# Low parts of the weighed values on VectorE instead of GpSimd, with a new order of turns and of the attention step

## The chip, the cores and the metric

One Trainium2 chip, all 8 cores, each with a share of the tokens. The metric is the device time of the slowest core in microseconds. The kernel before takes 537.98 us (median of 3 runs, 537.0 to 538.1).

## The reference

Local attention with a window of two tokens to each side over the normalised rows, added to the input; then an expert layer, again over normalised rows, added to that. Cut to what matters:

```python
x = x + attention(layernorm(x))                      # 2 x 4096 tokens of 256, window of 5 tokens
inputs = layernorm(x)
xn = batch_norm(inputs)                              # statistics over all 8192 tokens
q = xn @ w_q.T                                       # 2 halves x 8 heads x 128
sim = einsum(q, keys_p)                              # 64 scores for each half and head
scores, idx = top_k(sim, 8)
all_scores = scores[0][..., :, None] + scores[1][..., None, :]
sc, pk = top_k(all_scores, 8)                        # 8 pairs a head
indices = idx[0] * 64 + idx[1] at pk                 # of 4096 experts
hmid = sigmoid(sc) * gelu(inputs . down[indices])
x = x + sum(hmid * up[indices])
```

## The kernel before

Every core runs the attention over all windows it needs for the batch statistics, and the experts for its own 1024 tokens. All products of fp32 accuracy are made of three products of rounded parts: high by high, high by low, low by high. A low part is the value less its rounded high part, and so it costs an engine one subtraction.

*Attention.* 34 steps (`attention(half, par)` of each engine, step i) of two times 128 rows. PE projects (L734), transposes (L707), makes the values (L749), transposes the probabilities (L755), makes scores (L764) and the output (L774). ScalarE copies the transposed rows to their high part (L946) and to fp32 (L947), copies values (L952) and transposed probabilities (L956), normalises (L963), squares (L970) and makes the exponentials (L974). VectorE works through one list in order: low part of the rows (L1216), masked scores (L1224), aggregates (L1239), row maxima (L1243), epsilon (L1246), eight small root steps (L1114 to L1122), each waiting for the one before. `fill` puts other work between these steps: reciprocal (L1151), output (L1160), statistics of the input (L1175) and of the output (L1168). Then the bias (L1192), the counted scale (L1198) and the normalised output rows (L1204). GpSimd adds the bias (L600), sums (L622, L624) and takes low parts of the tables (L628). Sync's queue loads input rows and tables and stores rows and low parts of the tables.

*Crossing.* Batch statistics are summed by PE (L786) and finished by VectorE (L1288 to L1301). AHEAD = 7 hidden products (`hidden(d)`, L866: 12 matmuls, with low parts of the down table read back from memory into four buffers) go ahead of the first choice scores (`choice_scores`, L812). Sync's queue loads the low parts there and stores up_lo in turns with them.

*Experts.* All engines walk the same turns, from FIRST = -2, eight (TS) to a tile of 128 tokens; p = turn // 8, b = turn % 8. In a turn PE makes a hidden product of the group (two tiles), the gates of unit q (`gates`, L879, from one-hot rows and columns) and the sum of unit m (`add_up`, L848). VectorE weighs the hidden values with the gates (`weigh`, L1412), makes the one-hots (L1383) and gated columns (L1394) for two units ahead, and does one eighth of the choices of a tile (`choices`: best and named keys L1308 and L1314, pairs L1329, L1331, L1338, places L1344, keys L1351 and L1353, codes L1358 to L1365). ScalarE rounds the weighed values (`round_weights`, L1036), applies gelu (L1018), and every second tile takes the high part of a new group (`group_high`, L990) and scales it (`group_scaled`, L1005). GpSimd takes the low part of the weighed values (`split_weights`, L649) for tiles 0 to 5, from LAST = 6 on VectorE does (`split_last`, L1402). In GpSimd's form it waits also for the gated columns (`first_ready`). `add_up` waits for the low part, `gates` waits until the unit before is weighed, and the weighing waits for the gates.

What is in each turn is fixed by constants (SCORES_AT, INPUT_AT and others), so every engine's order is written out by hand, and data passes by semaphores alone.

Of the kernel before, what the change touches and what calls it, by code (L numbers as in the profile page):

```python
# [19 lines left out]
def window_attention_peer_kernel(  # L20
# [38 lines left out]
    NH = 8  # L59
# [19 lines left out]
    with ctx:  # L79
# [268 lines left out]
        wgt_split = sem("wgt_split")  # L348
        last_split = sem("last_split")
        y_done = sem("y_done")  # L350
# [37 lines left out]
        def hidden_at(turn):  # L388

            pieces = [(FIRST + (9 - FIRST) * k // (ST - AHEAD), AHEAD + k) for k in range(ST - AHEAD)]  # L390
            pieces += [(SECOND + (2 * ST - 8 - SECOND) * k // ST, ST + k) for k in range(ST)]
            pieces += [(ST * g - TS + 1 + k, ST * g + k) for g in range(2, GROUPS) for k in range(ST)]
            return [d for at, d in pieces if at == turn]

        def is_tile(t):
            return 0 <= t < TILES
# [16 lines left out]
        DOWN_AT = 3  # L413
        BEFORE_SUMS, AHEAD = 3, 7
        FIRST, SECOND = -2, 10
        SCORES_AT = 4
        INPUT_AT = 4
        SPREAD_AT, TANH_AT, PLACES_AT = 2, 3, 4
# [6 lines left out]
        def _(sp):  # L425
# [16 lines left out]
            def attention(half, par):  # L442
# [17 lines left out]
                if FOLD_AT - 9 <= i < FOLD_AT - 1 and (i - FOLD_AT) % 2:  # L460
                    u0 = UNITS // 4 * ((i - (FOLD_AT - 9)) // 2)
                    sp.dma_start(wquery_sb[:, u0:u0 + UNITS // 4, :],
                                 w_query.rearrange("(u p) n -> p u n", p=P)[:, u0:u0 + UNITS // 4, :]).then_inc(fold_in, 16)
                if i == OWN + 4:
                    for at in range(2):
                        last = stored(OWN - 1 - (OWN - 1 - at) % 2)
                        sp.wait_ge(x2_out[at], 16 * last)
                        sp.wait_ge(ln2_out[at], 16 * last)
                    load_choices(0)
                    load_choices(1)  # L470
# [59 lines left out]
            def experts(turn, p, b):  # L530
                for d in hidden_at(turn):
                    if d + 3 < ST * GROUPS:
                        load_down_lo(d + 3)
                k = AHEAD - 1 + turn - FIRST
                if k < ST:
                    store_up(k)
                if turn == 2 * TS - 3:
# [21 lines left out]
            for i in range(4):  # L559
                sp.wait_ge(down_out[i], 16 * ST // 4)  # L560
            for n in range(AHEAD + 3):
                if n >= 4:
                    store_up(n - 4)
                load_down_lo(n)
            turns(experts)
            store_tile(TILES - 1)
# [5 lines left out]
        def _(pool):  # L572
# [65 lines left out]
            def experts(turn, p, b):  # L638
                if is_tile(p) and b == SPLIT_AT:
                    split_gates(p, p % 2)  # L640
                if is_tile(p - 2) and p - 2 < LAST:
                    split_weights(TS * (p - 2) + b)

            def split_weights(m):

                wait(pool, wgt_rounded, m + 1)
                wait(pool, y_done, m - 1)
                wait(pool, first_ready, min(m + TS + 2, ST * GROUPS))
                g.tensor_tensor(wgt_lo[m % 2][:, :, :].rearrange("p x (b t) -> p x b t", b=TS), of_unit(m),  # L649
                                wgt_hi[m % 2].rearrange("p x (b t) -> p x b t", b=TS), ALU.subtract).then_inc(wgt_split, 1)  # L650

# [13 lines left out]
        def _(pe):  # L665
# [162 lines left out]
            def add_up(m):  # L828

                t, b = m // TS, m % TS  # L830
                if t >= LAST:
                    wait(pe, last_split, m - TS * LAST + 1)
                else:
                    wait(pe, wgt_split, m + 1)
                for n in (2 * b, 2 * b + 1):
# [76 lines left out]
        def _(act):  # L912
# [125 lines left out]
            def experts(turn, p, b):  # L1038
                if p % 2 == 0 and is_group(p // 2 + 1) and p > 0 and b == INPUT_AT:
                    group_high(p // 2 + 1)  # L1040
                    group_scaled(p // 2 + 1)
                if is_tile(p) and b == PLACES_AT:
# [3 lines left out]
                for d in hidden_at(turn):  # L1046
                    gelu(d)
                if is_tile(p) and b == CODES_AT:
                    copy_codes(p, p % 2)
                    if p == 0:  # L1050
                        group_high(1)
                        group_scaled(1)
# [45 lines left out]
        def _(dve):  # L1098
# [46 lines left out]
            def attention(half, par):  # L1145
                i = 2 * half + par
                fill = []

                def reciprocal():
                    wait(dve, p_ready, i - 1)  # L1150
                    v.reciprocal(rcp[:, :], rsum[par][:, :]).then_inc(rcp_ready, 1)  # L1151
# [26 lines left out]
                if is_step(i - 2):  # L1178
                    fill += [reciprocal, lambda: output(0), lambda: output(1)]
                if is_step(i + 3):  # L1180
                    fill += [lambda: xa_stats(0), lambda: xa_stats(1)]
                if is_step(i - 2):
# [5 lines left out]
                if is_step(i + 2) or is_step(i - 3):  # L1188
# [6 lines left out]
                    if is_step(n):  # L1195
                        if n == 0:
                            dve.wait_ge(late_in, 16 * 4)
                        v.tensor_scalar(rstd[par][:, NB:2 * NB], rstd_p[:, NB:2 * NB], counted_sb[:, n:n + 1], None,  # L1198
                                        ALU.mult).then_inc(counted_ready, 1)
                        dve.wait_ge(counted_ready, n + 1)  # L1200
                        wait(dve, ln2_out[1 - par], 16 * stored(n - 2))
# [10 lines left out]
                if is_step(i + 1):  # L1212
                    if i == -1:
                        split_products()
                    wait(dve, lnT_ready, i + 2)
                    v.tensor_tensor(lnT_lo[1 - par], ps_t, lnT_hi[1 - par], ALU.subtract).then_inc(lnT_split, 1)  # L1216
                    if i == -1:
                        split_values()
                if is_step(i):
                    mask = blocked_sb[:, 0, :] if i == 0 else blocked_sb[:, 1, :] if i == OWN - 1 else band[:, :]  # L1220
                    wait(dve, s_done, i + 1)
                    wait(dve, v_ready, i + 1)
                    for b in range(NB):
                        last = v.scalar_tensor_tensor(sm[:, b, :], ps_s[:, b, :], vu[par][:, b, H:H + 1],  # L1224
                                                      mask, ALU.add, ALU.add)
                    last.then_inc(masked, 1)
                ahead, behind = is_step(i + 3), is_step(i - 2)
# [13 lines left out]
                if is_step(i):  # L1241
                    wait(dve, masked, i + 1)
                    v.tensor_reduce(nmax[:, :], sm, AX.X, ALU.max, negate=True).then_inc(nmax_ready, 1)  # L1243
                if ahead or behind:
                    wait(dve, mv_ready, i + 4)
                    v.tensor_scalar(veps, mv[:, :, 1], EPS, None, ALU.add).then_inc(veps_ready, 1)  # L1246

            def split_products():
# [60 lines left out]

            def name_keys(n, p):  # L1310

                wait_apart(dve, top_ready, UNITS * n + NH * (p + 1))
                for h in range(NH):
                    v.max_index(topi[:, p * NH + h, :], top[:, p * NH + h, :],  # L1314
                                ps_sim[p][:, h * NK:(h + 1) * NK]).then_inc(topi_ready, 1)
# [7 lines left out]

            def best_pairs(n):

                first = top[:, 0:NH, :].unsqueeze(3).broadcast_to([P, NH, K, K])
                second = top[:, NH:UNITS, :].unsqueeze(2).broadcast_to([P, NH, K, K])
                wait(dve, tanh_ready, n)
                own(pair_ready, n + 1)(v.tensor_tensor(pair[:, :, :].rearrange("p h (i j) -> p h i j", i=K), first, second, ALU.add))  # L1329
                for h in range(NH):  # L1330
                    v.max(best[:, h, :], pair[:, h, :]).then_inc(best_ready, 1)  # L1331
# [66 lines left out]
            def split_last(m):  # L1398
# [3 lines left out]
                v.tensor_tensor(wgt_lo[m % 2][:, :, :].rearrange("p x (b t) -> p x b t", b=TS), of_unit(m),  # L1402
                                wgt_hi[m % 2].rearrange("p x (b t) -> p x b t", b=TS), ALU.subtract).then_inc(last_split, 1)

# [10 lines left out]
            def experts(turn, p, b):  # L1415
# [5 lines left out]
                if 0 <= q + 2 < ST * GROUPS:  # L1421
                    one_hots(q + 2, (q + 2) // TS, (q + 2) % TS)
                    first_parts(q + 2, (q + 2) // TS, (q + 2) % TS)
                if is_tile(p - 2) and p - 2 >= LAST:
                    split_last(TS * (p - 2) + b)
                if p % 2 == 0 and is_group(p // 2 + 1) and p > 0 and b == INPUT_AT:
                    group_low(p // 2 + 1)
                if turn == TS:
                    group_low(1)
                n, k = (turn - FIRST) // TS, (turn - FIRST) % TS  # L1430
                if is_tile(n):
                    choices[k](n)
            choices = (lambda n: (best_keys(n, 0, range(NH)), best_keys(n, 1, range(3))),
                       lambda n: (name_keys(n, 0), best_keys(n, 1, range(3, 5))),
                       lambda n: (best_keys(n, 1, range(5, NH)), name_keys(n, 1)),
                       best_pairs,
                       lambda n: name_pairs(n, range(6)),
                       lambda n: (name_pairs(n, range(6, NH)), pair_places(n)),
                       pick_keys, encode)
# [74 lines left out]
```

## Time and profile before

| | before |
|---|---|
| median of 3 runs | 537.98 us |
| profiled execution | 539.21 us |
| its span | 537.4 us (slowest core; the others 531.2 to 536.7) |
| PE busy | 482.8 us, 90% |
| VectorE busy | 456.0 us, 85% |
| ScalarE busy | 295.0 us, 55% |
| GpSimd busy | 235.6 us, 44% |
| of it L649 | 48 instructions, 64.9 us |
| granted TensorE clock, mean of the slowest core | 0.977 |

The page of the profile gives shares of the whole span. Attention lies before about 228 us and the experts after about 275 us, so each share mixes parts that have different limits. "Waits" tell which engine stood for which other; a "timeline" lists instructions by their start, and the distance between two starts on an engine is the time that the first one holds it (the duration is longer, as the end of one overlaps the next).

### The profile page before, as it was taken

How to read it: one execution, taken by the hardware profiler on the slowest of the kernel's cores; microseconds unless marked ns; L12 is line 12 of the kernel's file. 1: busy time of each engine (PE TensorE's matmuls, PEld its weight loads, DVE VectorE, ACT ScalarE, POOL GpSimd, SP SyncE). 2: the span in 40 equal slices, each digit the busy share in tenths (PEclk: the TensorE clock that was granted, in tenths of full speed). 3: DMA queues.
4: the chain of work that ended last, by engine and by line, in shares of the span. 5: the costliest groups of instructions: out<-in, count | busy, mean ns of one | idle time of the engine just before them, and what ended most of it. 6: DMA issues, size and time to landing. Idle time of an engine off the chain costs nothing.

```text
span 537.4 us, 14812 instructions; the slowest of 8 cores (531.2 to 537.4 us)
## 1 busy us (share of the span) xinstructions
PE 482.8 (90%) x5240; PEld 440.0 (82%) x5240; DVE 456.0 (85%) x1984; ACT 295.0 (55%) x728; POOL 235.6 (44%) x200
## 2 busy tenths in 40 slices
PE   3899889999999999878949798899989999975997
PEld 2799878998899998877848778889879898975887
DVE  2579799999998899973898987979869899799973
ACT  2389889899898888653532334233333334332222
POOL 1304767787776776737510132324314344233100
PEclk9999999999999999969989999899999999999999
DMA  5214655766534222008742664657746589687000
GB/s 144 73 44 114 199 160 176 215 179 195 178 99 139 80 91 87 1 4 272 239 153 72 206 190 145 187 178 220 221 156 204 186 247 302 194 252 241 16 13 11
DMA packets 53658, 81.73 MB, mean 152 GB/s; under 512 B 6096, under 2 KB 22480, under 8 KB 53584
## 3 DMA queue, kind: packets, MB, share of 16 engines
q1 hardware_dynamic: 53040, 80.26, 48.0%
q8 instruction: 42, 0.69, 0.5%
q10 hardware_dynamic: 544, 0.52, 0.3%
q14 instruction: 32, 0.26, 0.2%
HBM read 69.23 MB, written 11.53 MB: 150 GB/s over the span
## 4 chain that ended last, share of the span: by engine, by line
PE 32%; DVE 18%; issue 3%; ACT 1%; DMA 1%; POOL 0%; DVEq 0%; SPq 0%; ACTq 0%
PE bank L848 13%; PE bank L866 9%; PE bank L812 5%; PE both L879 4%; DVE topi L1314 3%; DVE grid L1412 3%; DVE cols_gate L1394 2%; DVE top L1308 1%; DVE room L1353 1%; DVE rows_hot L1383 1%; DMA down_lo<-down_lo_scratch 1%; DVE cols_hot L1383 1%; DVE room L1359 1%; DVE room L1351 1%; DVE besti L1338 1%
## 5 line engine op out<-in xcount | busy, mean ns | idle before, releaser
L649 POOL TENSOR_TENSOR wgt_lo<-grid,wgt_hi 128x512 fp32r<-128x512 f32 x48 | 64.9, 1351 | 130.3 <-DVE cols_gate L1394 93.3
L1036 ACT ACTIVATE wgt_hi<-grid 128x512 fp32r<-128x512 f32 x64 | 40.5, 632 | 78.1 <-PE bank L848 70.3
L1018 ACT ACTIVATE grid<-bank 128x512 f32<-128x512 f32 x64 | 38.3, 599 | 80.2 <-PE bank L866 80.2
L866 PE MATMUL bank<-ln_hi,down_hi 128*128 128x256 f32 x256 | 78.8, 308 | 0.9 <-DMA down_lo<-down_lo_scratch 0.9
L848 PE MATMUL bank<-up_hi,wgt_hi 128*128 128x256 f32 x256 | 78.4, 306 | 0.7 <-DVE xres L1372 0.6
L866 PE MATMUL bank<-ln_lo,down_hi 128*128 128x256 f32 x256 | 74.6, 291 | 0.0
L866 PE MATMUL bank<-ln_hi,down_lo 128*128 128x256 f32 x256 | 74.4, 290 | 0.0
L848 PE MATMUL bank<-up_hi,wgt_lo 128*128 128x256 f32 x256 | 72.9, 285 | 0.0
L734 PE MATMUL bank<-ln_hi,wgt_lo 128*128 128x256 f32 x272 | 59.4, 303 | 5.0 <-DVE ln_lo L1216 3.2
L879 PEld LDWEIGHTS both<-cols_gate,rows_hot 64*128 64x128 f16 x2048 | 31.0, 94 | 32.8 <-issue 27.4
L879 PE MATMUL both<-cols_gate,rows_hot 64*128 64x32 f16 x2048 | 36.8, 174 | 23.4 <-DVE grid L1412 22.7
L622 POOL TENSOR_TENSOR room<-room,flat 128x512 f32<-128x512 f32 x31 | 39.7, 1279 | 41.3 <-DVE flat L1204 41.3
L749 PE MATMUL bank<-wgt_hi,ln_hi 128*128 128x258 f32 x272 | 54.2, 297 | 0.9 <-DVE flat L1264 0.9
L848 PE MATMUL bank<-up_lo,wgt_hi 128*128 128x256 f32 x192 | 54.7, 285 | 0.0
L866 PEld LDWEIGHTS bank<-ln_hi,down_hi 128*128 128x128 f32 x256 | 51.3, 200 | 2.9 <-issue 1.4
L734 PEld LDWEIGHTS bank<-ln_hi,wgt_lo 128*128 128x128 f32 x272 | 45.0, 193 | 10.0 <-DVE ln_lo L1216 9.5
L866 PEld LDWEIGHTS bank<-ln_lo,down_hi 128*128 128x128 f32 x256 | 51.3, 200 | 1.4 <-issue 1.4
L848 PEld LDWEIGHTS bank<-up_hi,wgt_hi 128*128 128x128 f32 x256 | 48.9, 191 | 2.9 <-DVE wgt_lo L1402 1.5
L866 PEld LDWEIGHTS bank<-ln_hi,down_lo 128*128 128x128 f32 x256 | 51.2, 200 | 0.0
L1412 DVE TENSOR_TENSOR grid<-grid,both 128x512 f32<-128x512 f32 x64 | 43.4, 678 | 9.1 <-PE both L879 8.9
L848 PEld LDWEIGHTS bank<-up_hi,wgt_lo 128*128 128x128 f32 x256 | 49.2, 192 | 0.0
L600 POOL TENSOR_TENSOR flat<-flat 128x512 f32<-128x512 f32 x34 | 43.7, 1286 | 10.0 <-ACT flat L963 9.9
(156 smaller groups left out, 1384.1 us busy)
## 6 DMA issues: line engine op xcount, KB each, us to landing
up_lo<-up_lo_scratch SPq DMA_DIRECT2D x96, 256.0 KB, 3.7
down_lo<-down_lo_scratch SPq DMA_DIRECT2D x64, 256.0 KB, 4.1
flat<-x_tiles SPq DMA_DIRECT2D x34, 256.0 KB, 2.8
grid<-down_t SPq DMA_DIRECT2D x16, 256.0 KB, 4.6
down_lo_scratch<-down_lo SPq DMA_DIRECT2D x16, 256.0 KB, 3.5
grid<-up_c SPq DMA_DIRECT2D x16, 256.0 KB, 4.5
up_lo_scratch<-up_lo SPq DMA_DIRECT2D x16, 256.0 KB, 4.5
down_hi<-up_lo_scratch SPq DMA_DIRECT2D x16, 256.0 KB, 4.4
```

The source lines that it names most:

```text
L600: g.tensor_tensor(xb, xb, bv_sb[:, :].unsqueeze(1).broadcast_to([P, NB, H]), ALU.add).then_inc(xb_ready, 1)
L622: g.tensor_tensor(acc_mid[:, 0, :], acc_mid[:, 0, :], l2, ALU.add).then_inc(stats_added, 1)
L649: g.tensor_tensor(wgt_lo[m % 2][:, :, :].rearrange("p x (b t) -> p x b t", b=TS), of_unit(m), wgt_hi[m % 2].rearrange("p x (b t) -> p x b ...
L734: last = mm(ps_g[:, m, :], w, x_, start=(t_ == 0), stop=(t_ == len(terms) - 1))
L749: last = mm(ps_v[b], x_, w, start=(t_ == 0), stop=(t_ == len(terms) - 1))
L812: last = mm(ps_sim[m][:, :], lnbT[:, c, n % 2 * P:(n % 2 + 1) * P], fold[:, c, m * 512:(m + 1) * 512], start=(c == 0), stop=(c == HC - 1))
L848: last = mm(ps_y[:, t % 2, :], w[:, x, :], t_, start=(b == 0 and x == 0 and k == 0), stop=(b == TS - 1 and x == 2 * CS - 1 and k == 2))
L866: last = mm(ps_hid[s_ % 2][:, c * GT:(c + 1) * GT], w, x_, start=(m == 0), stop=(m == len(terms) - 1))
L879: last = mm(ps_gate[:, t % 2, j, :], rows_hot[s_ % 2][side, j // 2, :, j % 2], cols_gate[s_ % 2][side, m, j // 2, :, j % 2], start=(m == 0 ...
L1018: a(grid[d // ST % 2][:, :, d % ST, :, :].rearrange("p b c t -> p c b t"), ps_hid[d % 2][:, :].rearrange("p (c b t) -> p c b t", c=CS, b=S ...
L1036: a(wgt_hi[m % 2].rearrange("p x (b t) -> p x b t", b=TS), of_unit(m), ACT.Copy).then_inc(wgt_rounded, 1)
L1412: v.tensor_tensor(block_, block_, ps_gate[:, :, :, :].rearrange("p h j n -> p n j h"), ALU.mult).then_inc(gated, 1)
```

## The change

VectorE's low-part subtraction serves all tiles; GpSimd's is gone, with its own semaphore for the last tiles. In the turns, AHEAD is 6, hidden products of group 0 end one turn earlier, scores are made at b = 2 instead of 4, a group's input at b = 3 instead of 4, its scaling by ScalarE at b = 4 behind the rounding and the gelu, its low part at b = 4. The eight pieces of the choices are dealt out anew. Sync's queue issues seven table loads ahead of the first stores of up_lo, then two stores a turn, and loads the first two groups at step 28 instead of 9. In attention VectorE's list is ordered anew.

```diff
-        BEFORE_SUMS, AHEAD = 3, 7
+        BEFORE_SUMS, AHEAD = 3, 6
-        SCORES_AT = 4
-        INPUT_AT = 4
+        SCORES_AT = 2
+        INPUT_AT, LOW_AT, SCALED_AT = 3, 4, 4
...
-                if i == OWN + 4:
+                if i == FOLD_AT + 6:
...
-                k = AHEAD - 1 + turn - FIRST
-                if k < ST:
-                    store_up(k)
+                for k in range(AHEAD + 2 * (turn - FIRST), AHEAD + 2 * (turn - FIRST) + 2):
+                    if k < ST:
+                        store_up(k)
...
-            for n in range(AHEAD + 3):
-                if n >= 4:
-                    store_up(n - 4)
+            for n in range(7):
                 load_down_lo(n)
+            for n in range(4):
+                store_up(n)
+            for n in range(7, AHEAD + 3):
+                load_down_lo(n)
+                store_up(n - 3)
...
-                if is_tile(p - 2) and p - 2 < LAST:
-                    split_weights(TS * (p - 2) + b)
-
-            def split_weights(m):
-
-                wait(pool, wgt_rounded, m + 1)
-                wait(pool, y_done, m - 1)
-                wait(pool, first_ready, min(m + TS + 2, ST * GROUPS))
-                g.tensor_tensor(wgt_lo[m % 2][:, :, :].rearrange("p x (b t) -> p x b t", b=TS), of_unit(m),
-                                wgt_hi[m % 2].rearrange("p x (b t) -> p x b t", b=TS), ALU.subtract).then_inc(wgt_split, 1)
...
-                if t >= LAST:
-                    wait(pe, last_split, m - TS * LAST + 1)
-                else:
-                    wait(pe, wgt_split, m + 1)
+                wait(pe, wgt_split, m + 1)
...
                     group_high(p // 2 + 1)
-                    group_scaled(p // 2 + 1)
...
                 for d in hidden_at(turn):
                     gelu(d)
+                if p % 2 == 0 and is_group(p // 2 + 1) and p > 0 and b == SCALED_AT:
+                    group_scaled(p // 2 + 1)
...
                 if is_step(i - 2):
-                    fill += [reciprocal, lambda: output(0), lambda: output(1)]
+                    fill += [reciprocal]
                 if is_step(i + 3):
-                    fill += [lambda: xa_stats(0), lambda: xa_stats(1)]
+                    fill += [lambda: xa_stats(0)]
+                if is_step(i - 2):
+                    fill += [lambda: output(0), lambda: output(1)]
+                if is_step(i + 3):
+                    fill += [lambda: xa_stats(1)]
...
+                        if is_step(i + 1):
+                            split_rows()
                         dve.wait_ge(counted_ready, n + 1)
...
                 if is_step(i):
-                    wait(dve, masked, i + 1)
-                    v.tensor_reduce(nmax[:, :], sm, AX.X, ALU.max, negate=True).then_inc(nmax_ready, 1)
+                    mask_scores(1)
                 if ahead or behind:
                     wait(dve, mv_ready, i + 4)
                     v.tensor_scalar(veps, mv[:, :, 1], EPS, None, ALU.add).then_inc(veps_ready, 1)
+                if is_step(i):
+                    wait(dve, masked, 2 * (i + 1))
+                    v.tensor_reduce(nmax[:, :], sm, AX.X, ALU.max, negate=True).then_inc(nmax_ready, 1)
...
-                if is_tile(p - 2) and p - 2 >= LAST:
+                if is_tile(p - 2):
                     split_last(TS * (p - 2) + b)
-                if p % 2 == 0 and is_group(p // 2 + 1) and p > 0 and b == INPUT_AT:
+                if p % 2 == 0 and is_group(p // 2 + 1) and p > 0 and b == LOW_AT:
                     group_low(p // 2 + 1)
-                if turn == TS:
+                if turn == TS - 1:
                     group_low(1)
...
-            choices = (lambda n: (best_keys(n, 0, range(NH)), best_keys(n, 1, range(3))),
-                       lambda n: (name_keys(n, 0), best_keys(n, 1, range(3, 5))),
-                       lambda n: (best_keys(n, 1, range(5, NH)), name_keys(n, 1)),
-                       best_pairs,
-                       lambda n: name_pairs(n, range(6)),
-                       lambda n: (name_pairs(n, range(6, NH)), pair_places(n)),
+            choices = (lambda n: (best_keys(n, 0, range(NH)), name_keys(n, 0, range(2))),
+                       lambda n: (name_keys(n, 0, range(2, NH)), best_keys(n, 1, range(3))),
+                       lambda n: (best_keys(n, 1, range(3, NH)), name_keys(n, 1, range(5))),
+                       lambda n: (add_pairs(n), name_keys(n, 1, range(5, NH)), best_pairs(n, range(2))),
+                       lambda n: (best_pairs(n, range(2, NH)), name_pairs(n, range(4))),
+                       lambda n: (name_pairs(n, range(4, NH)), pair_places(n)),
                        pick_keys, encode)
```

`split_rows` is the low part of the rows (L1216) with its wait, `mask_scores(b)` one of the two masked scores (L1224). Where step i - 3 isn't one, the low part stays where it was.

## Rows read from the trace of the kernel before

**Rows 1.** Waits, attention, 80 to 157 us: who waited for whom, total, times, longest
```profile
ACT flat L974 <- DVE nmax L1243: 6.3, 13, 0.7
...
PE both L774 <- ACT flat L956: 2.7, 8, 0.4
PEld bank L734 <- DVE ln_lo L1216: 1.7, 5, 0.4
```
**Rows 2.** Timeline of VectorE, one attention step: start us, duration us, instruction
```profile
145.49 0.68 DVE L1216 TENSOR_TENSOR ln_lo<-bank,ln_hi 128x512 fp32r<-128x512 f32 x1
...
147.58 0.17 DVE L1116 SCALAR_TENSOR_TENSOR bank<-bank,rstd 128x4 f32<-128x4 f32 x1
147.79 0.48 DVE L1160 SCALAR_TENSOR_TENSOR flat<-both,rcp,flat 128x256 f32<-128x256 f32 x1
...
150.36 0.21 DVE L1198 TENSOR_SCALAR rstd<-bank,counted_sb 128x2 f32<-128x2 f32 x1
150.61 0.73 DVE L1204 TENSOR_SCALAR flat<-flat,mv,rstd 128x256 f32<-128x256 f32 x2
151.26 0.68 DVE L1216 TENSOR_TENSOR ln_lo<-bank,ln_hi 128x512 fp32r<-128x512 f32 x1
```
**Rows 3.** Timeline of VectorE, near the end of attention: starts of L1216
```profile
208.27 0.68 DVE L1216 TENSOR_TENSOR ln_lo<-bank,ln_hi 128x512 fp32r<-128x512 f32 x1
213.71 0.69 DVE L1216 TENSOR_TENSOR ln_lo<-bank,ln_hi 128x512 fp32r<-128x512 f32 x1
```
**Rows 4.** The chain that ended last, and ScalarE's timeline: start us, us, what
```profile
242.57 5.06 DMA down_lo<-down_lo_scratch
...
247.68 1.71 PE bank L866 x12
...
250.53 0.92 ACT lnbT L1005 x2
...
251.49 3.71 PE bank L812 x8
...
247.26 0.62 ACT L984 ACTIVATE up_hi<-grid 128x512 fp32r<-128x512 f32 x1
```
**Rows 5.** Timeline of VectorE, experts: the weighing of units 8 and 48
```profile
308.87 0.67 DVE L1412 TENSOR_TENSOR grid<-grid,both 128x512 f32<-128x512 f32 x1
...
475.88 0.69 DVE L1412 TENSOR_TENSOR grid<-grid,both 128x512 f32<-128x512 f32 x1
```
**Rows 6.** Waits, experts, 309 to 476 us: total, times, longest
```profile
DVE ln_lo L1276 <- ACT ln_hi L990: 7.0, 2, 3.7
DVE grid L1412 <- PE both L879: 6.7, 3, 2.8
...
DVE room L1351 <- ACT places L1077: 2.6, 2, 1.3
```
**Rows 7.** Windows: us, then busy PE, PEld, DVE, ACT, POOL, clock, DMA
```profile
444.00:476.00 32.00, 31.64 (x457) 28.34 (x455) 28.78 (x117) 12.09 (x26) 11.32 (x9) 1.00 0.77 240
476.00:503.00 27.00, 18.78 (x355) 17.28 (x355) 25.10 (x69) 7.47 (x18) 9.89 (x8) 0.94 0.62 201
```
**Rows 8.** Timeline of VectorE, tail; and line L1402's waits: total us, times
```profile
504.84 0.69 DVE L1402 TENSOR_TENSOR wgt_lo<-grid,wgt_hi 128x512 fp32r<-128x512 f32 x1
505.44 0.68 DVE L1412 TENSOR_TENSOR grid<-grid,both 128x512 f32<-128x512 f32 x1
...
  ACT wgt_hi L1036: 7.9, 9
```
**Rows 9.** Timelines of GpSimd and VectorE: the subtraction, and the product beside and without it
```profile
394.64 1.30 POOL L649 TENSOR_TENSOR wgt_lo<-grid,wgt_hi 128x512 fp32r<-128x512 f32 x1 [8.12 <-ACT wgt_hi L1036]
...
394.87 1.62 DVE L1353 TENSOR_TENSOR room<-room 128x1024 f16<-128x1024 f16 x1
...
292.02 0.69 DVE L1353 TENSOR_TENSOR room<-room 128x1024 f16<-128x1024 f16 x1
```

More of the change, by code:

```diff
@@ L348, in window_attention_peer_kernel @@
         wgt_split = sem("wgt_split")
-        last_split = sem("last_split")
         y_done = sem("y_done")
@@ L388, in hidden_at @@
         def hidden_at(turn):
-            pieces = [(FIRST + (9 - FIRST) * k // (ST - AHEAD), AHEAD + k) for k in range(ST - AHEAD)]
+            pieces = [(FIRST + (8 - FIRST) * k // (ST - AHEAD), AHEAD + k) for k in range(ST - AHEAD)]
             pieces += [(SECOND + (2 * ST - 8 - SECOND) * k // ST, ST + k) for k in range(ST)]
@@ L1147, in attention, with split_rows, mask_scores @@
                 fill = []
+                def split_rows():
+                    wait(dve, lnT_ready, i + 2)
+                    v.tensor_tensor(lnT_lo[1 - par], ps_t, lnT_hi[1 - par], ALU.subtract).then_inc(lnT_split, 1)
+                def mask_scores(b):
+                    mask = blocked_sb[:, 0, :] if i == 0 else blocked_sb[:, 1, :] if i == OWN - 1 else band[:, :]
+                    if b == 0:
+                        wait(dve, s_done, i + 1)
+                        wait(dve, v_ready, i + 1)
+                    v.scalar_tensor_tensor(sm[:, b, :], ps_s[:, b, :], vu[par][:, b, H:H + 1],
+                                           mask, ALU.add, ALU.add).then_inc(masked, 1)
                 def reciprocal():
@@ L1214, in attention @@
                         split_products()
-                    wait(dve, lnT_ready, i + 2)
-                    v.tensor_tensor(lnT_lo[1 - par], ps_t, lnT_hi[1 - par], ALU.subtract).then_inc(lnT_split, 1)
+                    if not is_step(i - 3):
+                        split_rows()
                     if i == -1:
@@ L1219, in attention @@
                 if is_step(i):
[L1220 to L1226, printed above, removed]
+                    mask_scores(0)
                 ahead, behind = is_step(i + 3), is_step(i - 2)
@@ L1308, in best_keys, with name_keys @@
                     v.max(top[:, p * NH + h, :], ps_sim[p][:, h * NK:(h + 1) * NK]).then_inc(top_ready, 1)
-            def name_keys(n, p):
-                wait_apart(dve, top_ready, UNITS * n + NH * (p + 1))
-                for h in range(NH):
+            def name_keys(n, p, heads):
+                if 0 in heads:
+                    wait_apart(dve, top_ready, UNITS * n + NH * (p + 1))
+                for h in heads:
                     v.max_index(topi[:, p * NH + h, :], top[:, p * NH + h, :],
@@ L1322, in own, with add_pairs @@
                 return then
-            def best_pairs(n):
+            def add_pairs(n):
                 first = top[:, 0:NH, :].unsqueeze(3).broadcast_to([P, NH, K, K])
@@ L1328, in best_pairs @@
                 wait(dve, tanh_ready, n)
-                own(pair_ready, n + 1)(v.tensor_tensor(pair[:, :, :].rearrange("p h (i j) -> p h i j", i=K), first, second, ALU.add))
-                for h in range(NH):
+                wait(dve, top_ready, UNITS * (n + 1))
+                v.tensor_tensor(pair[:, :, :].rearrange("p h (i j) -> p h i j", i=K), first, second, ALU.add).then_inc(pair_ready, 1)
+            def best_pairs(n, heads):
+                if 0 in heads:
+                    wait_apart(dve, pair_ready, n + 1)
+                for h in heads:
                     v.max(best[:, h, :], pair[:, h, :]).then_inc(best_ready, 1)
@@ L1402, in split_last @@
                 v.tensor_tensor(wgt_lo[m % 2][:, :, :].rearrange("p x (b t) -> p x b t", b=TS), of_unit(m),
-                                wgt_hi[m % 2].rearrange("p x (b t) -> p x b t", b=TS), ALU.subtract).then_inc(last_split, 1)
+                                wgt_hi[m % 2].rearrange("p x (b t) -> p x b t", b=TS), ALU.subtract).then_inc(wgt_split, 1)
             def weigh(q):
```

## The prediction

> **What bounds the kernel now.** I read the windows first, then the waits of each engine, and last the order of single instructions where two engines are both full. The kernel has three parts with different limits, so one share of busy time says nothing about it.
>
> *Attention* (34 steps, up to about 228 us). Between 80 and 157 us VectorE never waits for another engine. PE waits a little at two places, the probability transposes' copy by ScalarE (2.7 us) and the low part of the normalised rows (1.7 us), and ScalarE waits 6.3 us for the row maxima [rows 1]. In 77 us there are 77/5.775 = 13.3 steps. So per step PE stands (2.7+1.7)/13.3 = 0.33 us and ScalarE 6.3/13.3 = 0.47 us, while VectorE stands not at all. Its instruction for the low part starts at 145.49 and at 151.26 [rows 2]. The same distance, 5.76 to 5.79 us, stands between 21 of the 33 pairs of such starts. VectorE's own program is the period there: its list takes 5.775 us, PE's takes 5.775-0.33 = 5.44 and ScalarE's 5.30. A second witness: near the end, where VectorE no longer takes the statistics of new input rows, the period falls to 213.71-208.27 = 5.44 us [rows 3]. So about 5.4 is what the others allow.
>
> *The crossing* (about 238 to 274 us). The chain that ended last goes through a table load of 5.06 us that PE waits for, then the scaled group by ScalarE, then the first choice scores [rows 4], and from there through VectorE's choices for tile 0, one after another.
>
> *Experts* (from about 275 us). The subtraction in question runs on GpSimd there, once a turn, for tiles 0 to 5: 48 times. The weighing of unit 8 starts at 308.87 and that of unit 48 at 475.88 [rows 5]: 167.0 us for five tiles, 33.4 each. Between them VectorE waits 7.0+6.7+2.6 = 16.3 us [rows 6], so its list is occupied (167.0-16.3)/5 = 30.1 us a tile. PE has 31.64 us of work in the 32 us from 444 to 476, a whole tile without a wait of note [rows 7]: about 32.0 a tile. So PE bounds the middle, with VectorE 2 us a tile behind it. In the last tile with choices (476 to 503) hidden products are over: PE is busy 18.78 us and VectorE 25.10 of 27 [rows 7]. There VectorE bounds.
>
> **The change part by part.** There are three edits.
>
> *Edit A, VectorE's order in attention.* The low part of the rows is moved in front of the normalisation of the second rows, input statistics are put between reciprocal and output, and the masked scores are taken apart around the aggregates, with the maximum behind the next addition of epsilon. No arithmetic is added. What it removes are waits of VectorE for its own last write. Issue distances in the step [rows 2]: from the counted scale to the normalisation 150.61-150.36 = 0.25, where a neighbour of that size issues in 0.06: 0.19 gained. From the root step L1116 to the output 147.79-147.58 = 0.21: 0.14 gained. Sum: 0.33 a step, so VectorE's list is 5.44 us, as long as PE's. (The maximum, put between epsilon and the first root step, fills a third wait of this kind and is itself a little late behind the second mask; with PE at 5.44 I take nothing for it.) The gain of 0.33 times the 21 steps: **-6.9 us**. The four steps with folded keys are PE's and give nothing; the two slow steps near 62 and 70 us wait for transfers and give nothing. Bounds: 0 (the ring through ScalarE's copy is not shortened, and takes up the 0.33) and -8.6 (the third wait pays too, 0.08 more in each of 21 steps). The low part comes earlier by one normalisation, 0.65 us, so PE's small wait for it ends; I take the value at PE's own list, as the closing step lies on it.
>
> *Edit B, the crossing and the order of turns.* One hidden product fewer (AHEAD 7 to 6) lies ahead of the first choice scores, and the first seven table loads are issued before the first stores. Now the load that PE waits for flies from 242.57, behind a store that waits for GpSimd's second split, and PE starts its product at 247.68 as it lands [rows 4]. With the loads first it needs only two hidden products and leaves some 2 us sooner, so PE's wait goes. ScalarE's scaled group, whose last piece is at 250.53 now, follows a rounding with 0.96 us to the scores behind it. With one product fewer it follows the rounding one earlier, that of 247.26, which is done at 247.26+0.62 = 247.88; its first piece takes the 0.1 us that it takes now behind the rounding, so the scores start at 248.95 instead of 251.49: **-2.5 us**. The product moved goes into turn -2, where PE otherwise idles behind VectorE's choices. Bounds: -1.4 (one product, about the 1.71 of rows 4 less its latency) and -6.2 (GpSimd's splits also end before VectorE's place and key work, where four instructions stand behind them like the one in rows 9, 4x0.93 = 3.7 us).
> In the turns, the scores and the input of a group come earlier by two and one turns, and ScalarE scales the group behind its round and activation instead of ahead. Now VectorE waits 7.0 us in two times for that high part, and 1.3 us twice for the places queued behind it [rows 6]. These 9.6 us go; PE, which bounds there, keeps its work. What is late next: the scores in turn b=2 wait for the names of the tile before, which VectorE now ends in turn b=1. With VectorE a turn behind, PE waits there; the upper bound of the middle holds this. The names and pairs are also dealt out more evenly, with no instruction added.
>
> *Edit C, the subtraction.* GpSimd loses 48 instructions, VectorE gets them. The same instruction runs on VectorE for the last two tiles already; the next issues 505.44-504.84 = 0.60 us after it [rows 8]: 8 x 0.60 = 4.8 us a tile. On the other side, GpSimd's instruction at 394.64 ends at 395.94. VectorE's product that began at 394.87 took 1.62 us; with GpSimd idle it took 0.69 [rows 9]. So it stood 0.93 us until GpSimd was done. Of such a pattern there are three in each of the six tiles, the places, the product and one of the halvings, with 0.8 to 0.9 us each: 2.6 us a tile. VectorE's list becomes 30.1+4.8-2.6 = 32.3 us a tile beside PE's 32.0.
>
> The Trainium skill ("SBUF — State Buffer", Who interferes with whom) says that VectorE and GpSimd share a pair of ports as an exclusive lock, and that a VectorE instruction with two inputs in SBUF fully blocks behind a GpSimd instruction that reads SBUF. By that rule all 2.6 us go with the subtraction, as the sum has it; the trace agrees with 1.62 against 0.69 us. [...]
>
> Middle, five tiles: both lists are near 32.2, and turns are uneven: one of PE's eight holds the scores, 3.71 us more in rows 4, while VectorE's are about 32.3/8 = 4.0 each. Right after the long turn VectorE has caught up with PE and must then wait, newly, for ScalarE's rounded weights ahead of its subtraction; queued behind it on VectorE are choices and the next weighing, which PE waits for. In the tail that wait is 7.9 us in 9 times, 0.88 each [rows 8]. I take one a tile. With 32.3 and part of that hidden I put the tile at 33.0: 5 x (33.0-33.4) = **-2.0 us**. Bounds: -7 (PE's 32.0) and +5 (34.4: a wait in each of two turns and the late scores).
> The last tile with choices is VectorE's: seven subtractions more, 4.2 us, less 2.6: **+1.6 us**; bounds 0 and +4.2. Tile 0 (275 to 309) has no subtraction: 0, bounds -2 and +1. The tail is unchanged.
>
> Sum: -6.9-2.5-2.0+1.6 = -9.8 us against the profiled execution of 539.2 (span 537.4 and 1.8 around it): 529.4. The median of the runs shown is 538.0, 1.2 below, so the same step gives **528.2 us**.
>
> **The rivals.**
> *1. Attention does not move.* The steps hang on the ring PE, ScalarE, PE, and VectorE only fits it. For: PE waits for ScalarE's copy in 8 of 13 steps [rows 1]. Against: VectorE never waits, and the closing steps are shorter. Then -2.5-2.0+1.6 = -2.9: 535.1 us.
> *2. More comes than summed.* The crossing loses its four waits behind GpSimd (3.7 us) and the middle falls to PE's 32.0 (5 us more): 528.2-8.7 = 519.5 us.
> *3. Slower: VectorE waits at each subtraction.* It stands in order behind ScalarE's rounding, which stands behind PE's adding of two units before. The price is 0.88 us [rows 8] on top of 0.60, in each of eight turns: 30.1+8x1.48-2.6 = 39.3 a tile, 5x5.9 = +29.5, and in the last tile 7x1.48-2.6 = +7.8, with -9.4 from the rest: 565.9 us at full price. It decides from the point where these waits come in three turns or more a tile: 32.3+3x0.88 = 34.9, +7.5 in the middle, with the last tile's +1.6+2.6: 538.0-9.4+7.5+4.2 = 540.3 us. Against: once VectorE is behind PE by a microsecond the rounding is long done.
> *4. The waits in rows 9 are not GpSimd's doing* and stay: 34.9 a tile, +7.5, the last +4.2, so likewise 540.3 us. Against: in rows 9 GpSimd's end and the product's lie 0.55 us apart, about the time that the product takes alone.
>
> **How the numbers follow.** Forecast 0.57, rival 1 0.18, rival 2 0.09, rival 3 0.10, rival 4 0.06. A difference of 0.2%, 1.1 us, is about what a measurement of this kernel can tell from none. The forecast is faster but for 0.01; rival 1 with its bounds (530 to 540) is faster for 0.14 of its 0.18, same for 0.03; of rivals 3 and 4 0.02 end the same. Faster 0.79, same 0.05, slower 0.16. The range reaches from rival 2 to the point from which rivals 3 and 4 decide: 520 to 540.
>
> **What would show it.** Right: starts of the low part 5.4 to 5.5 us apart and VectorE waiting for PE now and then; the first scores at least 2 us earlier against the end of attention; no product of 1.6 us between 300 and 490 us; the starts of weighing 33 us a tile apart. Wrong: steps still 5.77 apart; tiles over 34 us with VectorE idle ahead of the subtraction; the first scores still behind a table load.

## The result and the profile after

The changed kernel is slower: a ratio of 1.0228 to the kernel before, 95% interval 1.0192 to 1.0265, so 550.2 us against 537.9. That it is slower is clear of the noise; whether by more than 2% is not, as the interval holds 1.02. (The plain median of its four runs is 553.12 us, because it also holds two disturbed runs, which the comparison leaves out.) 528.2 us were forecast, with a range of 520 to 540. The direction was wrong, and the time lies outside the range.

The profiled execution took 551.13 us with a span of 549.0 us, against 539.21 and 537.4. The head of the page of the changed kernel, with busy us, share of the span and number of instructions for each engine:

```profile
span 549.0 us, 14817 instructions; the slowest of 8 cores (540.9 to 549.0 us)
...
PE 483.8 (88%) x5240; PEld 440.5 (80%) x5240; DVE 462.0 (84%) x2032; ACT 295.0 (54%) x728; POOL 170.2 (31%) x152
```

GpSimd lost 65 us of work and VectorE gained 6 us. Of these, the five full tiles have 11.3 more (five times 4.8 for the subtractions, less some 2.5 that VectorE no longer stands behind GpSimd) and the last tile 1.2 more; the crossing has 4.5 less and attention 1.8 less. PE's and VectorE's shares hardly moved, and none of them tells that the kernel became slower.

What does tell it is the same set of marks in both timelines. A mark is the start of one instruction, taken on the slowest core of each run (core 7 before, core 6 after):

| from | to | before, us | after, us | change | forecast |
|---|---|---|---|---|---|
| start | second low part of the rows | 24.1 | 22.6 | -1.6 | 0 |
| second low part | 34th low part | 194.9 | 192.1 | -2.8 | -6.9 |
| 34th low part | first choice scores | 32.5 | 31.3 | -1.2 | -2.5 |
| first choice scores | first weighing | 29.0 | 34.1 | +5.0 | 0 |
| first weighing | unit 8 (tile 0) | 28.3 | 33.9 | +5.6 | 0 |
| unit 8 | unit 48 (five tiles) | 167.0 | 173.7 | +6.7 | -2.0 |
| unit 48 | unit 56 | 27.2 | 27.0 | -0.2 | +1.6 |
| unit 56 | end | 34.3 | 34.4 | +0.1 | 0 |

The changes add up to +11.6 us, as the spans do (549.0-537.4).

One mark moved by the edit itself: from the fourth step on, the low part stands one normalisation, some 0.65 us, earlier in its step than before. The second low part didn't move and the 34th did, so the table gives attention too much and the crossing too little. A mark that the edit leaves alone is the first product of the batch sums, here in PE's timelines of before and of after:

```profile
232.06 1.01 PE L786 MATMUL bank<-flat,room 128*128 128x1 f32 x4 [3.28 <-POOL room L624]
228.59 1.02 PE L778 MATMUL bank<-flat,room 128*128 128x1 f32 x4 [3.09 <-POOL room L626]
```

From the second low part to this product it is 208.0 us before and 206.0 after, -1.9; from there to the first choice scores 19.4 and 17.3, -2.1.

It isn't a matter of one core. The weighing's marks on the other cores give 28.4 to 29.6 us for tile 0 before and 32.6 to 34.0 after, and 165.2 to 166.7 before and 173.3 to 173.8 after for the five tiles. Most cores lost 8 us there, the slowest core of before less, since one of its tiles took 33.0 us where most others took 31.5.

### The profile page after: what moved, and what is told of

It reads as the page before. It is cut to its first block, busy times and chain, and to the rows that moved or that the text cites. A ratio compares the mean times of both kernels' runs of the same rounds, so it can differ in the third digit from the quotient of the medians.

```text
span 549.0 us, 14817 instructions; the slowest of 8 cores (540.9 to 549.0 us)
## 1 busy us (share of the span) xinstructions
PE 483.8 (88%) x5240; PEld 440.5 (80%) x5240; DVE 462.0 (84%) x2032; ACT 295.0 (54%) x728; POOL 170.2 (31%) x152
## 4 chain that ended last, share of the span: by engine, by line
PE 33%; DVE 32%; issue 6%; ACT 2%; POOL 1%; DMA 1%; DVEq 0%; SPq 0%
PE bank L804 6%; PE bank L855 6%; DVE grid L1423 6%; DVE wgt_lo L1413 5%; PE bank L837 5%; DVE topi L1319 4%; DVE cols_gate L1405 4%; PE bank L741 3%; PE bank L726 3%; PE both L766 2%; DVE top L1312 2%; PE bank L756 2%; DVE cols_hot L1394 2%; PE both L690 1%; DVE besti L1349 1%
## 5 line engine op out<-in xcount | busy, mean ns | idle before, releaser
L648 POOL TENSOR_TENSOR gate_parts<-gateT,gate_parts 128x64 f16<-128x64 f32 x8 | 2.6, 325 | 243.3 <-ACT gate_parts L1082 243.3
L868 PEld LDWEIGHTS both<-cols_gate,rows_hot 64*128 64x128 f16 x2048 | 31.1, 94 | 37.3 <-issue 32.5
L1413 DVE TENSOR_TENSOR wgt_lo<-grid,wgt_hi 128x512 fp32r<-128x512 f32 x64 | 44.1, 690 | 11.9 <-ACT wgt_hi L1025 11.9
```

The source lines that it names most:

```text
L868: last = mm(ps_gate[:, t % 2, j, :], rows_hot[s_ % 2][side, j // 2, :, j % 2], cols_gate[s_ % 2][side, m, j // 2, :, j % 2], start=(m == 0 ...
```

## What the two traces tell apart

No kernel was run that makes one edit alone, so the edits are separated only by where in time they can act; what is said below of causes is read from waits and chains in two traces, not shown by an experiment. VectorE's first added subtraction starts at 311.43 us in the trace of after. Whatever is lost ahead of that is not the subtraction's. That is 5.0+5.6 = 10.6 us, less 0.6 for that one instruction, and it belongs to the new order of turns and loads. For the 6.7 us of the five tiles both edits are in place, and the traces alone can't divide them.

**Attention: the wait moved to a ring through ScalarE.** The timeline of VectorE in the changed kernel, the low part of the rows (now line 1141) and the row maxima (line 1250), then ScalarE's timeline in the same step (start us, duration us, and idle time before it in brackets):

```profile
139.09 0.42 DVE L1250 TENSOR_REDUCE nmax<-flat 128x2 f32<-128x256 f32 x1
142.67 0.69 DVE L1141 TENSOR_TENSOR ln_lo<-bank,ln_hi 128x512 fp32r<-128x512 f32 x1 [0.20 <-ACT flat L936]
144.82 0.42 DVE L1250 TENSOR_REDUCE nmax<-flat 128x2 f32<-128x256 f32 x1
148.11 0.69 DVE L1141 TENSOR_TENSOR ln_lo<-bank,ln_hi 128x512 fp32r<-128x512 f32 x1
```

```profile
139.55 0.40 ACT L963 ACTIVATE flat<-flat,nmax 128x128 f32<-128x128 f32 x1 [0.32 <-DVE nmax L1250]
...
140.33 0.61 ACT L973 ACTIVATE down_hi<-grid 128x512 fp32r<-128x512 f32 x1
140.86 0.81 ACT L930 ACTIVATE flat<-bank,c_sb 128x256 f32<-128x256 f32 x2
...
142.04 0.59 ACT L936 ACTIVATE flat<-bank 128x512 f32<-128x512 f32 x1
```

Between 80 and 157 us VectorE, which had waited for nobody [rows 1], now waits for ScalarE's copy in nine steps. Waits of VectorE in that stretch (total us, times, longest):

```profile
DVE ln_lo L1141 <- ACT flat L936: 1.8, 9, 0.2
```

The steps are 5.44, 5.87 and 5.73 us long in turn, 17.04 for three, 5.68 each instead of 5.775. The starts of the maxima, 139.09 and 144.82, lie 5.73 apart, and the ring that sets this can be read off. Maximum to exponential: 139.55-139.09 = 0.46. Then ScalarE's list up to the end of the copy, with one table rounding (L973) in it: 142.63-139.55 = 3.08. The low part starts 0.04 later, and from it to the next maximum VectorE needs 144.82-142.67 = 2.15. The sum is 5.73. In the step without a table rounding ScalarE's part is 0.5 us shorter, VectorE doesn't wait, and the low part comes 5.44 us after the last one, the length that was worked out for PE's list. The next maximum comes 0.14 us late in that step (2.29 after the low part), which is why the next distance is 5.87 and not 5.73; what these 0.14 are was not traced. From maximum to maximum the steps are about 5.6 or about 5.73, and of three steps two are 5.73. In the four steps without table rounding after the folded keys the distances of the low parts are 5.44, 5.58, 5.44 and 5.43 us, which agrees.

The same ring can be added up from the timelines of before, in a step with a table rounding:

```profile
141.12 0.39 DVE L1243 TENSOR_REDUCE nmax<-flat 128x2 f32<-128x256 f32 x1
146.89 0.39 DVE L1243 TENSOR_REDUCE nmax<-flat 128x2 f32<-128x256 f32 x1
```

```profile
141.54 0.40 ACT L974 ACTIVATE flat<-flat,nmax 128x128 f32<-128x128 f32 x1 [0.35 <-DVE nmax L1243]
...
144.05 0.60 ACT L947 ACTIVATE flat<-bank 128x512 f32<-128x512 f32 x1
```

Maximum to exponential 0.42, exponential to the end of the copy 144.65-141.54 = 3.11, 0.04 to a low part if it stood ready, and from the low part [rows 2] to the maximum 146.89-145.49 = 1.40: an estimate of 4.97. So the ring was 0.8 us shorter than the step and VectorE never waited at it. The edit itself made it 0.75 us longer: with the low part in front of the normalisation (0.64 in the changed kernel), the normalisation now stands between the low part and the maxima that ScalarE waits for, and 1.40 became 2.15.

**The crossing: stores ahead of a load in Sync's queue.** Sync's queue in the changed kernel, loads of low parts of the down table (line 504) and stores of those of the up table (line 557), start and time spent issuing:

```profile
257.51 1.57 SPq L557 DMA_DIRECT2D up_lo_scratch<-up_lo  x2
259.13 1.23 SPq L504 DMA_DIRECT2D down_lo<-down_lo_scratch  x1
262.77 2.27 SPq L557 DMA_DIRECT2D up_lo_scratch<-up_lo  x2
265.08 0.92 SPq L504 DMA_DIRECT2D down_lo<-down_lo_scratch  x2
```

and the chain that ended last over the same time (start us, us, what):

```profile
260.25 0.02 ACT grid L1007
...
260.74 0.62 ACT up_hi L973
...
262.80 0.53 ACT up_hi L973
...
263.39 1.31 POOL up_lo L630
...
265.08 3.80 DMA down_lo<-down_lo_scratch
...
268.93 2.94 PE bank L855 x12
```

The first part went about as forecast: no load holds PE ahead of the first scores any more, and they start 2.1 us earlier against the first product of the batch sums (5.6 us earlier in all). But the change also puts two stores of the up table into a turn where there was one. A store waits in Sync's queue for GpSimd's low part, that for ScalarE's rounding, and the rounding for its place in ScalarE's turn behind a gelu. Between the load at 259.13 and the next at 265.08 the queue stands behind the last two stores. The load's own buffer had been free since the product that ended at 260.22; it lands at 268.88, and PE, with nothing else in order before that product, stands 4.3 us. The chain above is unbroken from rounding to product. Behind it, in PE's and ScalarE's order, are the codes and with them VectorE's first one-hots, for which VectorE waits 3.5 us: they come 0.04 us earlier than before (273.43 against 273.47), although the scores were 5.6 us earlier.

The load is one of two places where these 5.6 us went. The other comes first, at the places of tile 0. The scores of tile 1 in PE's timeline, then ScalarE, then VectorE's two waits:

```profile
255.19 3.60 PE L804 MATMUL bank<-fold,lnbT 128*128 128x512 f32 x8
260.25 0.60 ACT L1007 ACTIVATE grid<-bank 128x512 f32<-128x512 f32 x1 [3.75 <-PE bank L855]
263.74 1.50 DVE L1362 TENSOR_TENSOR room<-places,iota_keys 128x1024 f16<-128x1024 f16 x1 [4.85 <-ACT places L1067]
273.43 0.29 DVE L1394 TENSOR_TENSOR cols_hot<-iota_cols,codesT 128x256 f16<-128x256 f16 x1 [3.50 <-ACT gate_parts L1082]
```

VectorE stands 4.85 us at the places (0.38 before). ScalarE was waiting for a product from PE there, with the places' copy behind that gelu in its order, while PE made the scores of tile 1, which stand at b = 2 now instead of b = 4, ahead of that product. So from the first scores to the one-hots VectorE waits 4.5 us more at the places and 3.2 us more at the gates (3.50 against 0.28), and its list between them is 2.2 us shorter, of which 1.8 are two instructions that GpSimd's table work no longer holds: 27.5 us in place of 22.0. On the other cores it is the same: they wait 5.4 to 5.7 us at the places (0.4 to 0.8 before) and 1.7 to 5.3 us at the gates (0.6 at most before).

**Tile 0: scores at a low clock.** Waits and the scores of tile 2 in PE's timeline of the changed kernel, then the granted clock in windows (the number after the engines' busy times):

```profile
280.79 0.61 PE L868 MATMUL both<-cols_gate,rows_hot 64*128 64x32 f16 x32 [4.75 <-DVE grid L1423]
283.14 6.60 PE L804 MATMUL bank<-fold,lnbT 128*128 128x512 f32 x8 [1.74 <-DVE topi L1319]
```

```profile
274.00:282.00 8.00, 2.65 (x77) 2.33 (x76) 7.89 (x41) 2.11 (x4) 0.00 (x0) 0.80 0.19 65
276.00:278.00 2.00, 0.03 (x4) 0.00 (x0) 2.00 (x13) 1.01 (x3) 0.00 (x0) 1.00 0.40 131
278.00:280.00 2.00, 0.00 (x0) 0.00 (x0) 1.90 (x17) 0.00 (x0) 0.00 (x0) 0.70 0.00 0
282.00:286.00 4.00, 2.86 (x4) 1.34 (x5) 3.90 (x21) 0.00 (x0) 0.00 (x0) 0.50 0.01 4
288.00:289.00 1.00, 1.00 (x2) 0.34 (x1) 0.00 (x0) 0.00 (x0) 0.00 (x0) 0.50 0.00 0
289.00:290.00 1.00, 1.00 (x6) 0.61 (x5) 0.00 (x0) 0.00 (x0) 0.00 (x0) 0.98 0.00 0
```

PE was busy 2.65 of 8 us before 282, waiting for VectorE's first weighing and then for the names of tile 1. PE does next to nothing from 276 to 280, and within 278 to 280 the granted clock falls to 0.50, the lower of the two levels, 1.2 GHz; it stays there until 289. The eight matmuls of the scores take 6.60 us there, and the same eight take 3.67 at the full clock later (387.72 in the chain below). So 2.9 us are the clock's (1.6 to 3.0 on the eight cores, where the same matmuls take 5.2 to 6.7). What follows on VectorE is one wait:

```profile
293.15 0.69 DVE L1423 TENSOR_TENSOR grid<-grid,both 128x512 f32<-128x512 f32 x1 [6.38 <-PE both L868]
```

Before, the same scores stood two turns later and behind a stretch of 24 hidden matmuls. The clock was at 0.50 in that stretch too, but it was these 24 that ran slowly (4.20 us, against 2.87 for 24 at the full clock), while VectorE had its own list to do, and the scores behind them took 3.63. VectorE's longest wait between 275 and 309 us was 1.7 us then, 6.4 now. That is 4.7 of the 5.6 us, the one subtraction is 0.6, and 0.3 stay unexplained.

**The five tiles: two full lists that don't mesh.** Waits in the changed kernel from 314 to 488 us (total, times, longest):

```profile
DVE grid L1423 <- PE both L868: 7.7, 5, 1.9
PE both L868 <- DVE grid L1423: 7.1, 8, 2.3
DVE wgt_lo L1413 <- ACT wgt_hi L1025: 4.0, 5, 1.4
PE bank L804 <- DVE topi L1319: 3.0, 4, 0.8
```

VectorE's list is (173.7-7.7-4.0)/5 = 32.4 us a tile; 32.3 was worked out. Its waits are those two kinds, (7.7+4.0)/5 = 2.3 a tile, and 32.4+2.3 = 34.7 is the tile's time. The old ones [rows 6], for the group's high part and for the places, are gone. Once a tile, in four of the five, PE stands for the names of the tile before; then it makes scores, then the hidden product and the gates, and VectorE, whose weighing is behind the gates, stands 1.5 us. Right behind it comes the subtraction, with ScalarE's rounded weights 0.8 us late in the mean (0.44 to 1.36). The chain that ended last shows the passage in each tile, and nearly always VectorE alone on both sides of it; only ahead of the second passage is it PE. Here is the third:

```profile
387.72 3.67 PE bank L804 x8
391.39 1.43 PE bank L855 x12
392.82 0.50 PE both L868 x32
393.32 1.60 PE bank L837 x12
...
395.89 0.63 ACT wgt_hi L1025
396.55 0.69 DVE wgt_lo L1413
```

Before, that passage lay on PE, and so did most of the rest (PE is 73% of the chain from 309 to 476 us), so it was mainly a piece of PE's list. Now it stands in a gap of VectorE's list, which is as long as PE's.

**GpSimd's hold on VectorE.** The product that stood 0.93 us behind GpSimd [rows 9] takes 0.69 us in all eight tiles now. One of the six in the tiles that had the subtraction on GpSimd:

```profile
402.08 0.69 DVE L1364 TENSOR_TENSOR room<-room 128x1024 f16<-128x1024 f16 x1
```

In each of the six the places take 0.20 us and both halvings 0.29, where before the places took 0.99 to 1.32 and one of the halvings 1.2. The places of the first tile still take 1.19 us, and there GpSimd is at its table work. So the 2.6 us a tile were GpSimd's.

## Why the prediction was wrong, by its steps

*The bounds of the kernel.* That PE bounds the middle, VectorE attention, and VectorE the last tile with choices was read right; the marks of after carry it.

*Edit A, -6.9 forecast, -2.8 measured at the low parts and -1.9 free of the moved mark.* The term was mis-sized. The 21 steps gave 2.4 us and not 6.9; the two slow steps near 62 and 70 us took 0.65 more instead of nothing. The step that failed is that "VectorE's list is 5.44 us, as long as PE's" sets the step: in two steps of three the ring by way of ScalarE with a table rounding in it takes 5.73. The idle time of each engine was turned into a limit of its own, 5.30 for ScalarE, but that was a mean over steps with and without rounding, and a list's length is not a ring's. The low bound of that term, "0 (the ring through ScalarE's copy is not shortened, and takes up the 0.33)", named the ring and left it unpriced. It was 4.97, which alone would have let the 5.44 through. "The low part comes earlier by one normalisation, 0.65 us" was counted for PE alone; that the maxima then come one normalisation later behind it is what made the ring 5.73. Both parts stand in the timeline of before and could have been added.

*Edit B, the crossing, -2.5 forecast.* Ahead of the first scores it gave -2.1 (-1.2 by the moved mark): PE's wait for the load is gone as said. Between the first scores and the first weighing the forecast had 0 and +5.0 came. Two steps failed there. One is "the product moved goes into turn -2, where PE otherwise idles", with nothing said about the stores that are moved along with it: with two stores a turn the last ones stand in Sync's queue ahead of a load, the last one a turn before ScalarE rounds its value, and that load costs PE 4.3 us and VectorE 3.5. The other is that the scores' place at b = 2 was followed only in the tiles: in the crossing PE makes them ahead of the product for which ScalarE, and behind it the copy of the places, waits, and VectorE stands 4.85 us.

*Edit B, the turns.* "The upper bound of the middle holds this" was the answer to scores that wait for names. In tile 0 nothing was priced for it, with bounds of -2 and +1, and +5.6 came, about half of it through the clock. The 9.6 us of old waits are gone from the middle as worked out; what they were worth in time was not more than the new waits.

*Edit C.* The parts were right: 0.60 an instruction, 2.6 us back from GpSimd, a list of 32.3 (32.4 measured), one wait of about 0.88 for rounded weights a tile (0.8 measured). The step that failed is the last one, "with 32.3 and part of that hidden I put the tile at 33.0". The tile takes 34.7: nothing of that wait was hidden, and 1.5 us behind the scores were left out, though the waiting for names that starts them was named. Two lists of 32.4 and 32.0 were taken as if they could slide freely against each other, and once a tile they can't. The stated upper bound of 34.4 was near. The forecast of -2.0 missed +6.7. How much of the 6.7 us is the subtraction's and how much the scores' new place stays open: a kernel with each alone was not tried.

*The last tile, +1.6 forecast, -0.2 measured.* VectorE had waited 1.1 us there before and waits for nobody now, which covers most of the added 1.6. The other 0.7 us were not traced.

*The rivals.* Rival 1 was right that attention hangs on a ring by way of ScalarE, in two of three steps, but its ring was one that VectorE only fits, and this one was made longer by the change; none of its times fits. Rival 2 did not come as a whole; two of its four waits behind GpSimd in the crossing did go, and were hidden by the new waits there. Rival 3 needed the wait at the subtraction in three turns of a tile; it came in one. Rival 4 falls with the free products. The forecast and all rivals missed the 10.6 us between the first scores and unit 8 (the places, the load, and the scores at the low clock): the two rivals that were slower looked for the loss at the subtraction and at GpSimd.

The Trainium skill ("Perfetto Trace Analysis", Optimizing Scalar/DVE Operations) says that with a saturated VectorE it may make sense to move some work to ScalarE or even GpSimd, and adds that between GpSimd and VectorE moving might not help, as they share a read port. This change goes the other way. The trace has both sides: 4.8 us a tile were added to VectorE's list and 2.6 came back, and the list became as long as PE's. The Trainium skill's rule on the shared ports ("SBUF — State Buffer", Who interferes with whom) agrees for the product, with its two inputs: 1.56 to 1.62 us beside GpSimd before and 0.69 without it, in all six tiles. The instruction of the places, with one input, was held and freed as well (in the median 1.00 and 0.20 us).

## What to carry to other kernels

Follow each queue past everything that is moved into it, to the engine that each entry waits for: a store that waits for a computed value holds up the loads behind it (here a load that could have gone at 260.2 left at 265.1, and PE stood 4.3 us). Moving an entry in one engine's order delays what stands behind it there, and through it the other engines' orders, so an earlier place is followed at the start of the pipeline too, not only in its steady part. When two engines have lists of nearly the same length, their sum of waits is read at the one place in the period where both orders meet, here scores behind names and gates behind scores, not from the lengths of the lists. And a ring that is shorter than the present period shows no wait in a trace: add it up, in the new order of the instructions, before taking the next longest list as the new bound.

## What was not expected of the hardware

The granted clock fell to 0.50 between 278 and 280 us, after PE had been busy 0.03 us from 276 to 280, and stayed there until 289, though PE was busy nearly all the time from 283 on. The eight matmuls that came right then took 6.60 us instead of 3.67. The kernel before had a stretch at 0.50 in tile 0 as well, and VectorE did not wait at it. Which work stands first after a thin stretch of PE decides what the low clock costs.
